# Splitting the attention output on VectorE instead of GpSimd, in a decoder block's self-attention

## Chip, cores and metric

One core of a Trainium2 chip runs the whole program. The metric is the device time of one execution in microseconds (us).

## What is computed

A decoder block over x of 32 batches x 100 tokens x 256 features: self-attention, cross-attention to a context, and a routed mixture of 8 experts, each behind a layer norm and a residual. The change is in the first of the three:

```python
x = x + attn(layernorm(x), wq, wk, wv, wo)
def attn(x, wq, wk, wv, wo):            # 16 heads of 64
    xq, xk, xv = (einsum('bsh,oh->bso', x, w) for w in (wq, wk, wv))
    xq, xk, xv = (t.reshape(32, 16, 100, 64) for t in (xq, xk, xv))
    p = softmax(einsum('bhid,bhjd->bhij', xq, xk) * 64 ** -0.5)
    out = einsum('bhij,bhjd->bhid', p, xv).reshape(32, 100, 1024)
    return einsum('bso,ho->bsh', out, wo)
```

The reshape doesn't transpose: a batch's 100 x 1024 values are 1600 rows of 64, a head is 100 consecutive rows of them, and one token's 1024 outputs are 16 consecutive rows of the heads' results.

## The kernel before

**Quads and rounds.** `self_attention` works through eight quads of four batches (`quad(q, last)` on every engine). A quad has a body, in which TensorE fills the query, key and value projections (`body_fills`), and then rounds r = -1 to 10 (`ROUNDS` = 8 and `TAIL` = 3). A round handles two "groups" (`in_round(r)`), each one batch's four heads. The software pipeline is deep: in round r TensorE computes the scores of round r, the weighted sums (probabilities times values) of round r-2, the transposed scores of round r-1 and their shift by the row maxima (`diag`, L677), and last the transposes of the normalized outputs of round r-2 (L702). In rounds 8 to 10 it mixes in the first projections of the next quad (`AHEAD`).

**Engines.** Each engine has its own instruction stream, in the order of the code, and semaphores between them. In a round ScalarE does the exponentials (`probs`, L368), the four copies of the turned outputs out of PSUM (`turned_part`, L378) and two operand copies. VectorE does the row maxima (L529), the reciprocals and `o_norm` (L537, L541), the residual (L554) and an operand copy (L231). GpSimd does the two `diag` products (L437) and the split below.

**The output projection.** A matmul at full fp32 precision is made of three in the faster `F32R` format (`split3`, L52 to L54): the value is split into leading bits (`hi`) and the rest (`lo`). The turned outputs of a round go from the PSUM tile `ps_ot` by ScalarE into a staging tile `o_part` (two buffers, in the space of `w_stage`, so that the profile names it `w_stage`), and from there GpSimd's `split_outputs` casts them into `o_hi` (L423) and subtracts to get `o_lo` (L425). Its read pattern takes every eighth element of `o_part`, so that in `o_hi[128, 2, NT, S]` each tile `t` holds the 100 tokens side by side:

```python
src = o_part[:, r % 2].rearrange("p g (s t) -> p g t s", t=NT)
```

After every fourth round (`last_round_of_pair`) TensorE projects two batches: 2 x 8 tiles x 3 = 48 matmuls whose stationary operand is `hi[:, t, :]` or `lo[:, t, :]` (128 x 100) and whose moving operand is 256 columns of `wo`. It waits for `o_lo_ready` ahead of them (L683). The first two batches of a quad are projected in round 6 into `ps_p`, the second two in round 10 into `ps_ot`. The first transposes that come after a round's copies wait for `ot_copied_act` (L700), since they overwrite `ps_ot`.

Of the kernel before, what the change touches and what calls it, by code (L numbers as in the profile page):

```python
# [111 lines left out]
def self_attention(nc, c, x, wqkT, wvT, woT, v_dram, xs):  # L112
# [5 lines left out]
    with ExitStack() as ctx:  # L118
        def sb(name, shape, dt=F32):
            return ctx.enter_context(nc.sbuf_tensor(name, shape, dt))  # L120
# [4 lines left out]
        def sem(name):  # L125
            return ctx.enter_context(nc.semaphore(name))
# [23 lines left out]
        probs = sb("probs", [S, 2, GH * S])  # L150
        recip = sb("recip", [S, 2, GH])
        o_norm = sb("o_norm", [S, 2, GH * HD1])
        o_hi = sb("o_hi", [128, 2, NT, S], F32R)
        o_lo = sb("o_lo", [128, 2, NT, S], F32R)
        SQ = S // GB
        o_part = w_stage[:].rearrange("p i k n -> p (i k n)")[:, 0:4 * SQ * NT].rearrange("p (u g c) -> p u g c", u=2, g=2)

        ps_p = [psum(f"ps_p{i}", [128, 512]) for i in range(2)]
        ps_s = [psum(f"ps_s{i}", [128, 512]) for i in range(2)]
# [39 lines left out]
        o_ready = sem("o_ready")  # L199
        ot_ready = sem("ot_ready")  # L200
        ot_copied_act = sem("ot_copied_act")
        o_hi_ready = sem("o_hi_ready")
        o_lo_ready = sem("o_lo_ready")
        y_ready = sem("y_ready")
        x1_ready = sem("x1_ready")

# [57 lines left out]
                ins = copy(out, src[:, odd::2, :])  # L264
            return ins

        def turned_part(r, a, odd):

            src = ps_ot[64 * a:64 * a + 64, 0:4 * S].rearrange("p (g w k two) -> p g w k two", g=2, w=2, two=2)
            dst = o_part[64 * odd:64 * odd + 64, r % 2].rearrange("p g (w a k) -> p g w a k", w=2, a=2)  # L270
            return dst[:, :, :, a, :], src[:, :, :, :, odd]

        block = ctx.enter_context(nc.Block())

# [36 lines left out]
        @block.scalar  # L311
        def _(act):

            for i, w in enumerate((wqkT[:, 0:O1], wqkT[:, O1:2 * O1])):
                act.dma_start(w_stage[:, i], w.rearrange("(k p) n -> p k n", p=128)).then_inc(w_loaded[i], 16)
            for i in range(2):
                act.wait_ge(w_loaded[i], 16)
                act.copy(w_hi[:, i], w_stage[:, i]).then_inc(w_hi_ready, 1)

            def leading_bits(q):  # L320
                for k in range(KD):
                    act.wait_ge(filled, q * FILLS + (k + 1))
                    act.copy(x_hi[:, k], bank(k)[:, 0:QT_TOK]).then_inc(drained_act, 1)

            def heads_out(q, f):
                act.wait_ge(filled, q * FILLS + (PLACE[f] + 1))
                spread(act.copy, f, 0).then_inc(drained_act, 1)

            def values_out(q, f):
                i, v = value_slot(f)  # L330
                act.wait_ge(filled, q * FILLS + (PLACE[f] + 1))
                if i >= 2:
                    act.wait_ge(v_stored[i - 2], q * 16 + 16)
                else:
                    reach(act, v_stored[i + 2], q * 16)
                act.copy(v_tok[0:64, i % 2, 512 * v:512 * (v + 1)], bank(f)[0:64, :]).then_inc(drained_act, 1)

            def round_operands(q, r):
                if r >= 2:
                    act.wait_ge(scores_ready, q * GQ + 2 * (r - 1))  # L340
                pair_keys(act.copy, r, 0).then_inc(k_pair_act, 1)
                act.copy(q_hi[:, r % 2], q_t[:, r // GB, GH * S * (r % GB):GH * S * (r % GB + 1)]
                         ).then_inc(q_hi_ready, 1)

            def quad(q, last):
                for f in body_fills():
                    if f < FV:
                        heads_out(q, f)
                    else:
                        values_out(q, f)  # L350
                act.wait_ge(drained_act, q * FILLS + ROUNDS_FROM)
                act.wait_ge(drained_dve, q * FILLS + ROUNDS_FROM)
                if isinstance(q, int) and q == 0:
                    act.wait_ge(pairs_cleared, 1)
                round_operands(q, 0)
                for r in range(-1, ROUNDS + TAIL):
                    for f in values_in(r):
                        values_out(q, f)
                    if r == ROUNDS and not last:
                        leading_bits(q + 1)  # L360
                    for f in AHEAD.get(r, ()):
                        if not last:
                            heads_out(q + 1, f)
                    for g in in_round(r - 1):
                        act.wait_ge(shifted_ready, q * GQ + (g + 1))
                        if g >= 2:
                            act.wait_ge(pv_ready, q * GQ + (g - 1))
                        act.activation(probs[:, g % 2], ps_t[g % 2][0:S, 0:GH * S], ACT.Exp,  # L368
                                       scale=HD1 ** -0.5).then_inc(probs_ready, 1)
                    for g in in_round(r - 2)[0:1]:  # L370
                        act.wait_ge(ot_ready, q * GQ + (g + 2))
                        if isinstance(q, int) and q == 0 and r - 2 < 2:
                            act.wait_ge(vo_lo_ready, 2)
                        else:
                            act.wait_ge(o_lo_ready, q * ROUNDS + (r - 3))
                        for a in range(2):
                            for odd in range(2):
                                act.copy(*turned_part(r - 2, a, odd)).then_inc(ot_copied_act, 1)  # L378
                    if -1 <= r < ROUNDS - 2:
                        round_operands(q, r + 2)  # L380

            leading_bits(0)
            for f in range(FQ, FQ + 4):
                heads_out(0, f)
            quad(0, False)
            with act.Fori(1, QUADS - 1) as q:
                quad(q, False)
            quad(QUADS - 1, True)

        @block.gpsimd  # L390
        def _(pool):
# [19 lines left out]
            split_weights(0)  # L411
            split_weights(1)

            def split_outputs(q, r):

                s0 = SQ * (r % GB)
                hi, lo = (t[:, :, :, s0:s0 + SQ] for t in (o_hi, o_lo))
                src = o_part[:, r % 2].rearrange("p g (s t) -> p g t s", t=NT)
                pool.wait_ge(ot_copied_act, q * 2 * GQ + 4 * (r + 1))
                if r % GB == 0:  # L420
                    reach(pool, y_ready, q * QUAD + 2 * (r // GB))
                pool.sem_inc(pool_passed, 1)
                pool.tensor_copy(hi, src).then_inc(o_hi_ready, 1)  # L423
                pool.wait_ge(o_hi_ready, q * ROUNDS + (r + 1))
                pool.tensor_tensor(lo, src, hi.bitcast(F32), ALU.subtract).then_inc(o_lo_ready, 1)  # L425

            def quad(q, last):
                if not last:
                    inverse_root(q + 1)
                for r in range(ROUNDS + TAIL):  # L430
                    if r >= 3:
                        split_outputs(q, r - 3)
                    for g in in_round(r):
                        pool.wait_ge(max_ready, q * GQ + (g - g % 2 + 2))
                        if g >= 2:
                            pool.wait_ge(shifted_ready, q * GQ + (g - 1))
                        pool.tensor_tensor(diag[:, g % 2],  # L437
                                           c.neg_ident[0:S, 0:S].unsqueeze(1).to_broadcast([S, GH, S]),
                                           row_max[:, g // 2 % 2, g % 2].unsqueeze(2).to_broadcast([S, GH, S]),
                                           ALU.mult).then_inc(diag_ready, 1)  # L440

            quad(0, False)
            with pool.Fori(1, QUADS - 1) as q:
                quad(q, False)
            quad(QUADS - 1, True)

# [1 line left out]
        def _(dve):  # L448
# [50 lines left out]
            def quad(q, last):  # L499
# [23 lines left out]
                for r in range(-1, ROUNDS + TAIL):  # L523
                    for n, g in enumerate(in_round(r)):

                        dve.wait_ge(scores_ready, q * GQ + (g + 1))
                        if r >= 2:
                            dve.wait_ge(diag_ready, q * GQ + 2 * (r - 1))
                        dve.reduce_max(row_max[:, r % 2, :, 2 * n:2 * n + 2].rearrange("p g h -> p h g"),  # L529
                                       ps_s[n][0:S, :].rearrange("p (h j) -> p h j", h=2)[:, :, 0:2 * S].rearrange(  # L530
                                           "p h (g j) -> p h g j", g=2), AX_X).then_inc(max_ready, 1)
                    for f in values_in(r):
                        values_out(q, f)
                    for g in in_round(r - 2):
# [34 lines left out]
        def _(pe):  # L569
# [25 lines left out]
            def quad(q, last):  # L595
# [24 lines left out]
                for r in range(-1, ROUNDS + TAIL):  # L620
# [59 lines left out]
                    for g in in_round(r - 3):  # L680
                        if last_round_of_pair(r - 3):
                            i = batch_of(g)
                            pe.wait_ge(o_lo_ready, q * ROUNDS + (r - 2))  # L683
                            if i >= 2:
                                pe.wait_ge(x1_ready, q * QUAD + 2)
                            if isinstance(q, int) and q == 0:
                                pe.wait_ge(vo_lo_ready, 2)
                            hi, lo = (t[:, i % 2] for t in (o_hi, o_lo))
                            wo_hi, wo_lo = (w[:, 3].rearrange("p k n -> p (k n)").rearrange(
                                "p (t n) -> p t n", n=D) for w in (w_hi, w_lo))  # L690
                            for t in range(NT):
# [3 lines left out]
                    for g in in_round(r - 2):  # L695
# [1 line left out]
                        if g == 0:  # L697
                            reach(pe, x1_ready, q * QUAD)
                        if g >= 2:
                            pe.wait_ge(ot_copied_act, q * 2 * GQ + 2 * (g - g % 2))  # L700
                        for w in range(2):
                            ins = pe.transpose(ps_ot[:, 2 * S * (g % 2) + S * w:2 * S * (g % 2) + S * (w + 1)],  # L702
                                               o_norm[:, g % 2, 128 * w:128 * (w + 1)], c.ident[0:S, 0:S])
# [1422 lines left out]
```

## Time and profile before

| | us |
|---|---|
| median of 3 runs | 1658.88 (1656.73 to 1659.95) |
| the profiled execution | 1658.88 |
| its span in the trace | 1657.1 |
| TensorE, matmuls (PE) / weight loads (PEld) busy | 1446.5 / 1250.0 |
| VectorE (DVE) / ScalarE (ACT) / GpSimd (POOL) busy | 962.8 / 760.2 / 563.7 |
| self-attention | about 0 to 673 |
| cross-attention, routing and experts | the rest |

In the rows, L12 is line 12 of the kernel, `out<-in` are the tiles, 128x256 is partitions by elements, `x4` merges four instructions. PEld are TensorE's weight loads, which overlap its matmuls. The trace gives a matmul's length with its pipeline's latency, so the distance from one start to the next says more than the length.

### The profile page before, as it was taken

The page shows a single profiled execution, that of the slowest core. Times are in us where ns is not written, and L with a number is a line of the kernel's source. Part 1 is how long each engine was busy: PE and PEld are TensorE (multiplying, and loading weights), DVE is VectorE, ACT ScalarE, POOL GpSimd, SP SyncE. Part 2 cuts the span into 40 slices and gives each one's busy share as a digit, 9 for nine tenths or more (in the row PEclk, how much of TensorE's full clock was granted, in tenths as well). Part 3 has the DMA queues.
Part 4 walks back from the last instruction along what each step waited for, and adds up shares of the span by engine and source line. Part 5 has one row for each costly group of instructions (what it writes and reads, how often), then busy time and mean ns, then how long its engine had stood idle before and what let it go on. Part 6 is the DMA issues. An engine that isn't in the chain of part 4 may idle for free. (4 is left out here: it accounts for less than half of the span.)

```text
span 1657.1 us, 39281 instructions
## 1 busy us (share of the span) xinstructions
PE 1446.5 (87%) x12244; PEld 1250.0 (75%) x12244; DVE 962.8 (58%) x2371; ACT 760.2 (46%) x1830; POOL 563.7 (34%) x692
## 2 busy tenths in 40 slices
PE   4789899999999998479999999999986119999997
PEld 3688878888887877368888888888866118888886
DVE  5547475656566665157777777767653215555553
ACT  4547464655555565035655555555651002222221
POOL 5244353525252617512222222222202443333332
PEclk9899999999999999679999999999995559999999
DMA  5703030303021221387676666767621413555551
GB/s 180 208 2 81 1 79 2 77 13 66 17 62 34 45 44 37 78 216 193 179 198 180 189 186 184 199 176 200 172 73 53 143 57 126 188 184 189 180 182 51
DMA packets 159950, 195.71 MB, mean 118 GB/s; under 512 B 83724, under 2 KB 128307, under 8 KB 159636
## 3 DMA queue, kind: packets, MB, share of 16 engines
q1 hardware_dynamic: 154356, 186.09, 40.6%
q0 software_dynamic: 3968, 6.59, 1.2%
q10 hardware_dynamic: 1568, 2.30, 0.5%
q8 instruction: 32, 0.52, 0.1%
q14 instruction: 26, 0.21, 0.0%
HBM read 138.63 MB, written 58.05 MB: 119 GB/s over the span
## 5 line engine op out<-in xcount | busy, mean ns | idle before, releaser
L1209 DVE TENSOR_REDUCE row_max<-psb_s 100x1 f32<-100x361 f32 x512 | 263.4, 531 | 140.1 <-PE psb_s L1352 134.2
L1101 ACT ACTIVATE probs<-psb_t 121x400 f32<-121x400 f32 (+1 forms) x384 | 190.5, 508 | 115.2 <-PE psb_t L1362 112.5
L1352 PE MATMUL psb_s<-k,q 97*100 97x362 f32 x512 | 185.3, 364 | 15.2 <-DVE row_max L1209 9.4
L437 POOL TENSOR_TENSOR diag<-neg_ident,row_max 100x400 fp32r<-100x400 f32 x128 | 112.2, 898 | 183.0 <-DVE row_max L529 158.2
L1362 PE MATMUL psb_t<-q,k 98*121 98x200 f32 (+1 forms) x768 | 147.5, 274 | 1.9 <-ACT probs L1101 1.7
L2032 PE MATMUL psd_h<-h_in,w_sb 128*128 128x256 f32 x640 | 144.2, 384 | 1.4 <-ACT h_in L1898 1.4
L2040 PE MATMUL psd_y<-w_sb,hid 128*128 128x256 f32 x640 | 144.5, 379 | 0.0
L2032 PEld LDWEIGHTS psd_h<-h_in,w_sb 128*128 128x128 f32 x640 | 123.5, 193 | 19.0 <-issue 1.8
L2040 PEld LDWEIGHTS psd_y<-w_sb,hid 128*128 128x128 f32 x640 | 120.1, 190 | 15.5
L1362 PEld LDWEIGHTS psb_t<-q,k 98*121 98x121 f32 (+1 forms) x768 | 125.4, 184 | 6.1 <-ACT probs L1101 2.7
L1352 PEld LDWEIGHTS psb_s<-k,q 97*100 97x100 f32 x512 | 85.7, 168 | 41.5 <-DVE row_max L1209 27.2
L1913 ACT ACTIVATE hid<-psd_h,b_sb 128x256 f32<-128x256 f32 x100 | 47.4, 474 | 147.0 <-PE psd_h L2032 147.0
L378 ACT COPY w_stage<-ps_ot 64x200 f32<-64x200 f32 x256 | 81.8, 320 | 65.8 <-PE ps_ot L702 60.9
L1375 PE MATMUL psb_o<-probs,v_ext 121*32 121x100 f32 (+1 forms) x3072 | 92.5, 253 | 0.0
L1873 POOL DMA_INDIRECT out<-res,token x40 | 40.9, 1022 | 151.1 <-DVE res L2000 145.0
L264 ACT COPY q_t<-ps_p 64x200 f32<-64x200 f32 x112 | 57.2, 511 | 73.1 <-PE ps_p L54 72.2
L423 POOL CAST o_hi<-w_stage 128x400 fp32r<-128x400 f32 x64 | 59.1, 924 | 88.1 <-ACT w_stage L378 88.1
L52 PE MATMUL ps_p<-x_lo,w_hi 128*128 128x400 f32 x224 | 82.6, 369 | 4.7 <-DVE q_t L264 0.2
L1898 ACT ACTIVATE h_in<-psd_x,bet,gam 128x256 f32<-128x256 f32 x40 | 20.4, 561 | 139.6 <-PE psd_x L2012 139.6
L529 DVE TENSOR_REDUCE row_max<-ps_s 100x4 f32<-100x400 f32 x128 | 67.6, 571 | 28.4 <-PE ps_s L633 27.9
L425 POOL TENSOR_TENSOR o_lo<-w_stage,o_hi 128x400 fp32r<-128x400 f32 x64 | 82.4, 1287 | 5.1
L368 ACT ACTIVATE probs<-ps_t 100x400 f32<-100x400 f32 x128 | 57.6, 501 | 55.5 <-PE ps_t L677 55.5
(226 smaller groups left out, 3604.6 us busy)
## 6 DMA issues: line engine op xcount, KB each, us to landing
w_sb<-in_w SPq DMA_DIRECT2D x40, 1024.0 KB, 7.6
packed_keys<-k_st SPq DMA_DIRECT2D x32, 724.0 KB, 3.5
k<-packed_keys SPq DMA_DIRECT2D x64, 362.0 KB
v_rows<-v_tok SPq DMA_DIRECT2D x32, 400.0 KB
v_ext<-v_rows SPq DMA_DIRECT2D x32, 400.0 KB
q<-packed_queries SPq DMA_DIRECT2D x64, 200.0 KB
k<-packed_keys SPq DMA_DIRECT2D x64, 181.0 KB
c_t<-in_contextT SPq DMA_DIRECT2D x32, 361.0 KB, 4.6
```

The costliest lines, as they stand in the source:

```text
L52: pe.matmul(out, hi_l, lo_r, start=first, stop=False)
L378: act.copy(*turned_part(r - 2, a, odd)).then_inc(ot_copied_act, 1)
L425: pool.tensor_tensor(lo, src, hi.bitcast(F32), ALU.subtract).then_inc(o_lo_ready, 1)
L437: pool.tensor_tensor(diag[:, g % 2], c.neg_ident[0:S, 0:S].unsqueeze(1).to_broadcast([S, GH, S]), row_max[:, g // 2 % 2, g % 2].unsqueeze( ...
L529: dve.reduce_max(row_max[:, r % 2, :, 2 * n:2 * n + 2].rearrange("p g h -> p h g"), ps_s[n][0:S, :].rearrange("p (h j) -> p h j", h=2)[:, ...
L1101: act.activation(probs[0:KT[kt], u % 2, kt], ps_t[i % 2][0:KT[kt], 0:4 * S], ACT.Exp, scale=HD2 ** -0.5).then_inc(probs_ready, 1)
L1209: dve.reduce_max(row_max[:, p, h:h + 1], ps_s[h % 2][0:S, 0:S2], AX_X).then_inc(max_ready, 1)
L1352: pe.matmul(ps_s[h % 2][0:S, 0:S2E], q2[0:97, p, u, g, S * a:S * (a + 1)], k2[0:97, p, u, g], start=True, stop=True).then_inc(scores_ready, 1)
L1362: ins = pe.matmul(ps_t[i % 2][0:n, 2 * S * g:2 * S * (g + 1)], k2[:, p, u, g, rows], q2[:, p, u, g], start=True, stop=True)
L1375: ins = pe.matmul(ps_o[32 * h:32 * (h + 1), S * u:S * (u + 1)], v_ext[0:n, p, kt, 4 * u + h, :], probs[0:n, u % 2, kt, S * h:S * (h + 1)], ...
L2032: ins = pe.matmul(ps_h[f % 4][:, 0:T], c.w1_sb[:, p, k, 128 * f:128 * (f + 1)], h_in[:, p, k], start=(k == 0), stop=(k == KD - 1))
L2040: ins = pe.matmul(ps_y[t][:, 0:D], hid[:, f, 128 * t:128 * (t + 1)], c.w2_sb[:, p, f, :], start=(f == 0), stop=(f == NF - 1))
```

## The change

The split of the attention output into `o_hi` and `o_lo` leaves GpSimd. ScalarE's four copies write `o_hi` directly (the copy rounds to the format), and VectorE makes `o_lo` in four subtractions a round, out of `ps_ot` and `o_hi`, right behind the maxima of the next round. The staging tile goes. `o_hi` and `o_lo` now keep the order in which the copies write them; the projection picks the tokens of tile `t` with a step of eight elements. The transposes and the projection wait for VectorE's semaphore `ot_copied_dve`. GpSimd keeps `diag` and the inverse roots, and its first quad no longer stands outside of the loop.

```diff
--- before.py
+++ after.py
@@ -150,10 +150,8 @@
-        o_hi = sb("o_hi", [128, 2, NT, S], F32R)
-        o_lo = sb("o_lo", [128, 2, NT, S], F32R)
-        SQ = S // GB
-        o_part = w_stage[:].rearrange("p i k n -> p (i k n)")[:, 0:4 * SQ * NT].rearrange("p (u g c) -> p u g c", u=2, g=2)
+        o_hi = sb("o_hi", [128, 2, ROWS // 2], F32R)
+        o_lo = sb("o_lo", [128, 2, ROWS // 2], F32R)
@@ -199,8 +197,7 @@
-        o_hi_ready = sem("o_hi_ready")
-        o_lo_ready = sem("o_lo_ready")
+        ot_copied_dve = sem("ot_copied_dve")
@@ -264,11 +261,13 @@
-        def turned_part(r, a, odd):
+        def turned_part(g, a, odd):
 
             src = ps_ot[64 * a:64 * a + 64, 0:4 * S].rearrange("p (g w k two) -> p g w k two", g=2, w=2, two=2)
-            dst = o_part[64 * odd:64 * odd + 64, r % 2].rearrange("p g (w a k) -> p g w a k", w=2, a=2)
-            return dst[:, :, :, a, :], src[:, :, :, :, odd]
+            base = quarter_of(g) * GH * S // 2
+            hi, lo = (t[64 * odd:64 * odd + 64, :, base:base + GH * S // 2].rearrange(
+                "p g (w a k) -> p g w a k", w=2, a=2)[:, :, :, a, :] for t in (o_hi, o_lo))
+            return src[:, :, :, :, odd], hi, lo
@@ -369,13 +368,12 @@
                     for g in in_round(r - 2)[0:1]:
                         act.wait_ge(ot_ready, q * GQ + (g + 2))
-                        if isinstance(q, int) and q == 0 and r - 2 < 2:
-                            act.wait_ge(vo_lo_ready, 2)
-                        else:
-                            act.wait_ge(o_lo_ready, q * ROUNDS + (r - 3))
+                        if g == 2 * GB:
+                            act.wait_ge(y_ready, q * QUAD + 2)
                         for a in range(2):
                             for odd in range(2):
-                                act.copy(*turned_part(r - 2, a, odd)).then_inc(ot_copied_act, 1)
+                                src, hi, _ = turned_part(g, a, odd)
+                                act.copy(hi, src).then_inc(ot_copied_act, 1)
@@ -411,36 +409,19 @@
-            def split_outputs(q, r):
-
-                s0 = SQ * (r % GB)
-                hi, lo = (t[:, :, :, s0:s0 + SQ] for t in (o_hi, o_lo))
-                src = o_part[:, r % 2].rearrange("p g (s t) -> p g t s", t=NT)
-                pool.wait_ge(ot_copied_act, q * 2 * GQ + 4 * (r + 1))
-                if r % GB == 0:
-                    reach(pool, y_ready, q * QUAD + 2 * (r // GB))
-                pool.sem_inc(pool_passed, 1)
-                pool.tensor_copy(hi, src).then_inc(o_hi_ready, 1)
-                pool.wait_ge(o_hi_ready, q * ROUNDS + (r + 1))
-                pool.tensor_tensor(lo, src, hi.bitcast(F32), ALU.subtract).then_inc(o_lo_ready, 1)
-
             def quad(q, last):
...
@@ -529,6 +510,14 @@
                                            "p h (g j) -> p h g j", g=2), AX_X).then_inc(max_ready, 1)
+                    for g in in_round(r - 3)[0:1]:
+                        if g == 2 * GB:
+                            dve.wait_ge(y_ready, q * QUAD + 2)
+                        for a in range(2):
+                            dve.wait_ge(ot_copied_act, q * 2 * GQ + (2 * g + 2 * a + 2))
+                            for odd in range(2):
+                                src, hi, lo = turned_part(g, a, odd)
+                                dve.tensor_tensor(lo, src, hi.bitcast(F32), ALU.subtract).then_inc(ot_copied_dve, 1)
                     for f in values_in(r):
@@ -680,12 +669,12 @@
                             i = batch_of(g)
-                            pe.wait_ge(o_lo_ready, q * ROUNDS + (r - 2))
+                            pe.wait_ge(ot_copied_dve, q * 2 * GQ + 2 * (2 * (r - 3) + 2))
...
-                            hi, lo = (t[:, i % 2] for t in (o_hi, o_lo))
+                            hi, lo = (t[:, i % 2, :].rearrange("p (s t) -> p t s", t=NT) for t in (o_hi, o_lo))
@@ -697,7 +686,7 @@
                         if g >= 2:
-                            pe.wait_ge(ot_copied_act, q * 2 * GQ + 2 * (g - g % 2))
+                            pe.wait_ge(ot_copied_dve, q * 2 * GQ + 2 * (g - g % 2))
```

In GpSimd's `quad` the loop over rounds with `split_outputs` becomes one over groups, with the same wait, product and increment for each.

## Rows read from the trace of the kernel before

**Rows 1.** The page, part 1: busy time, share of the span, instructions.
```profile
PE 1446.5 (87%) x12244; PEld 1250.0 (75%) x12244; DVE 962.8 (58%) x2371; ACT 760.2 (46%) x1830; POOL 563.7 (34%) x692
```

**Rows 2.** Busy time by stretches: one quad; PE, PEld, DVE, ACT, POOL, clock, DMA.
```profile
200.00:280.00 80.00, 74.69 (x593) 64.59 (x592) 50.24 (x119) 47.25 (x110) 32.62 (x34) 1.00 0.18 41
```

**Rows 3.** Waits in 140 to 600 us: total, times, longest, in us.
```profile
PE ps_p L52 <- POOL o_lo L425: 10.0, 6, 1.7
```

**Rows 4.** TensorE in order of time, one quad: start, length, [idle before <-releaser].
```profile
235.64 0.69 PE L633 MATMUL ps_s<-k_pair,q_hi 128*100 128x256 f32 x4
236.17 0.84 PE L651 MATMUL ps_o<-v_ext,probs 100*100 100x65 f32 x8
...
238.53 0.61 PE L677 MATMUL ps_t<-diag,ones_r 100*100 100x400 f32 x2
238.98 0.51 PE L702 MATMUL ps_ot<-ident,o_norm 100*128 100x100 f32 x4
239.26 0.69 PE L633 MATMUL ps_s<-k_pair,q_hi 128*100 128x256 f32 x4
...
245.78 0.61 PE L677 MATMUL ps_t<-diag,ones_r 100*100 100x400 f32 x2
248.06 0.36 PE L52 MATMUL ps_p<-w_lo,o_hi 128*100 128x256 f32 x1 [1.68 <-POOL o_lo L425]
...
253.71 0.28 PE L54 MATMUL ps_p<-w_hi,o_hi 128*100 128x256 f32 x1
...
257.45 0.50 PE L702 MATMUL ps_ot<-ident,o_norm 100*128 100x100 f32 x4
...
258.02 0.78 PEld L651 LDWEIGHTS ps_o<-v_ext,probs 100*100 100x100 f32 x8 [0.26 <-ACT probs L368]
...
270.93 0.36 PE L52 MATMUL ps_ot<-w_lo,o_hi 128*100 128x256 f32 x1 [2.35 <-POOL o_lo L425]
```

**Rows 5.** VectorE in order of time, the same quad.
```profile
236.14 1.06 DVE L529 TENSOR_REDUCE row_max<-ps_s 100x4 f32<-100x400 f32 x2 [0.86 <-PE ps_s L633]
237.11 0.17 DVE L537 RECIPROCAL recip<-ps_o 100x4 f32<-100x4 f32 x1
...
237.97 0.42 DVE L541 TENSOR_TENSOR o_norm<-ps_p,recip 100x256 f32<-100x256 f32 x1
...
256.54 0.42 DVE L541 TENSOR_TENSOR o_norm<-ps_p,recip 100x256 f32<-100x256 f32 x1
...
267.53 1.02 DVE L264 COPY q_t<-ps_p 64x200 f32<-64x200 f32 x2 [0.38 <-PE ps_p L54]
```

**Rows 6.** GpSimd in order of time, the same quad.
```profile
236.39 1.67 POOL L437 TENSOR_TENSOR diag<-neg_ident,row_max 100x400 fp32r<-100x400 f32 x2
...
240.26 1.68 POOL L437 TENSOR_TENSOR diag<-neg_ident,row_max 100x400 fp32r<-100x400 f32 x2
```

**Rows 7.** ScalarE in order of time, the same quad.
```profile
262.39 1.35 ACT L378 COPY w_stage<-ps_ot 64x200 f32<-64x200 f32 x4
```

**Rows 8.** Groups by shape: busy us, mean ns of one, idle before.
```profile
L529 DVE TENSOR_REDUCE row_max<-ps_s 100x4 f32<-100x400 f32 x96 | 50.7, 571 | 21.1 <-PE ps_s L633 20.8
...
L264 DVE COPY q_t<-ps_p 64x200 f32<-64x200 f32 x78 | 39.8, 510 | 8.4 <-PE ps_p L54 7.9
...
L541 DVE TENSOR_TENSOR o_norm<-ps_o,recip 100x256 f32<-100x256 f32 x48 | 20.4, 424 | 1.6
...
L378 ACT COPY w_stage<-ps_ot 64x200 f32<-64x200 f32 x192 | 61.4, 320 | 49.0 <-PE ps_ot L702 45.3
...
L264 ACT COPY q_t<-ps_p 64x200 f32<-64x200 f32 x78 | 39.8, 510 | 59.4 <-PE ps_p L54 58.8
...
L423 POOL CAST o_hi<-w_stage 128x400 fp32r<-128x400 f32 x64 | 59.1, 924 | 88.1 <-ACT w_stage L378 88.1
...
L1005 POOL CAST c_hi<-c_t 128x722 fp32r<-128x722 f32 x32 | 25.1, 785 | 158.7 <-PE psb_p L54 145.3 <-issue 13.4
...
L405 POOL CAST w_hi<-w_stage 128x2048 fp32r<-128x2048 f32 x2 | 3.8, 1901 | 3.8 <-DMA w_stage<-in_wvT 3.8
```

More of the change, by code:

```diff
@@ L429, in quad @@
                     inverse_root(q + 1)
[L430 to L443, printed above, removed]
+                for g in range(GQ):
+                    pool.wait_ge(max_ready, q * GQ + (g - g % 2 + 2))
+                    if g >= 2:
+                        pool.wait_ge(shifted_ready, q * GQ + (g - 1))
+                    pool.tensor_tensor(diag[:, g % 2],
+                                       c.neg_ident[0:S, 0:S].unsqueeze(1).to_broadcast([S, GH, S]),
+                                       row_max[:, g // 2 % 2, g % 2].unsqueeze(2).to_broadcast([S, GH, S]),
+                                       ALU.mult).then_inc(diag_ready, 1)
+            with pool.Fori(0, QUADS - 1) as q:
                 quad(q, False)
```

## Prediction, made before the result

> **What bounds the kernel now.** I read the page first: TensorE is busy 87% of the span, no other engine above 58% [rows 1]. The change touches only self-attention, eight "quads" (groups of four batches). The table by stretches shows for one of them that TensorE is busy 74.7 of 80 us, VectorE 50, GpSimd 33 [rows 2]. So I asked what TensorE waits for there. Its only large waits are for `o_lo` of GpSimd, one ahead of the first half of each quad's output projection and one ahead of the second [rows 3]; in the time-ordered view they are 1.68 and 2.35 us. That view also gives the rhythm: a round of the attention loop takes 239.26 - 235.64 = 3.62 us and shows no gap, so here TensorE is the bound [rows 4]. In VectorE's view of the same round the reader is to see slack: the last `o_norm` ends at 237.97 + 0.42 = 238.39, and the transposes that need it start at 238.98 [rows 4, 5]. GpSimd has none: two `diag` products, a cast and a subtraction fill 236.39 to 240.26 = 3.87 us against 3.62, so it falls behind round by round and ends late [rows 6].
>
> **Part 1, the split leaves GpSimd.** 64 casts and 64 subtractions go, nearly all of it beside TensorE's work. What was on the path is the tail of the last split. First half of a quad: the projection started at 248.06; without the wait it would follow the `diag` matmul of 245.78 by the 0.45 us that the transposes follow it by in other rounds (238.53 to 238.98), so at 246.23 [rows 4]. VectorE's new subtractions of that round end some 3.0 us after the round's scores start (0.50 + 0.97 + 1.54, below), the projection's place is 3.35 us after them. Gain 1.83 us a quad.
>
> **Part 2, ScalarE.** Its four copies a round stay (1.35 us for four, [rows 7]) and only change their target, from the staging tile to `o_hi`; element order and runs are as before. I cost that at nothing: the copies lie beside TensorE's next scores and weighted sums, and only the subtractions, queued behind the maxima, wait for them. Without this cover each late copy would cost its 0.34 us.
>
> **Part 3, four subtractions a round on VectorE,** 64x200 out of PSUM, queued between the maxima and the reciprocals. No row has this form. Length: 256 elements from PSUM take 424 ns, 400 take 571, so about 1.02 ns an element and 424 - 57 = 367 ns for 200 [rows 8]. Do neighbours overlap? Two maxima of 571 ns take 1.06 us together, so 0.08 us overlap; two copies that write different halves of the partitions, 510 ns each, take 1.02, no overlap [rows 5, 8]. The new ones alternate halves (`64 * a`, `64 * odd`), like the copies: 4 x 0.367 + 0.08 = 1.54 us. Bounds: 4 x 0.28 = 1.12 with overlap, 4 x 0.51 = 2.04 by the copies' length. I take 1.54, as the halves alternate.
>
> The Trainium skill ("VectorE: DVE Perf Modes", section "Two Vector instructions with no wait between them") says that an instruction starting in another quadrant of partitions than the last one is held until the earlier ones have finished. The pair of copies agrees.
>
> On the path: the round closes a loop, from scores to the start of the maxima 0.50, maxima 0.97, reciprocals and `o_norm` 1.28, then transposes, then the next scores 0.28 later. The slack is 238.98 - 238.39 = 0.59, less 0.06 for the signal (the projection of 248.06 started 0.05 after GpSimd's end). A round that is short of slack grows by 1.54 - 0.53 = 1.01 us. That holds in rounds 3, 4 and 5: +3.0 us a quad. What stands behind the subtractions on VectorE is `o_norm`, and TensorE waits for it.
>
> **Part 4, the second half of a quad.** Round 7: `o_norm` ends at 256.96, the transposes start at 257.45; now 256.96 + 1.54 + 0.06 = 258.56, so 1.11 late. 0.26 of that vanishes, as TensorE waited that long for `probs` anyway. Later rounds have fillers (projections of the next quad), and there the chain runs from ScalarE to VectorE. Its copies of round 6 end at 263.74, some 0.96 later now: 264.70. Behind them half a split 0.75, `o_norm` 1.28, the four head copies 2.1, the last split 1.5, the signal 0.06: the projection starts at 270.39 where it was 270.93 [rows 4, 5, 7]. So the second half gives 0.54 us, its own lateness included.
>
> Order of the engines alone: 3.0 - 1.83 - 0.54 = +0.65 us a quad, +5 us over eight.
>
> **Part 5, the layout of `o_hi` and `o_lo`.** GpSimd's cast also sorted the elements, so that each weight tile `hi[:, t, :]` was contiguous. Now it is every eighth element, 32 bytes apart, in all 96 weight loads of a quad. No row shows a strided weight load. What rows show of far-apart accesses in SBUF: GpSimd's cast reading with this very step, 400 elements, 924 ns, where contiguous casts of 722 and 2048 elements take 785 and 1901, which is 0.84 ns an element and 515 for 400: +1.02 ns an element. ScalarE writing 64 bytes apart takes 510 ns against 320 for the same 200 elements, +0.95; VectorE 510 against about 367, +0.7 [rows 8]. Each ends at 1.75 to 1.86 ns an element.
>
> The Trainium skill ("Advanced Engine Details and Errata", section "SBUF Cachelines") says that SBUF is kept in 16-byte lines and that an access to another line each time costs speed. Those three rows agree; by it the total would be near 1709, without it 1664.
>
> What the step does to TensorE: a load of 100 columns takes at most 0.84/8 = 0.105 us today, where only 65 columns move (236.17); in the projection it hides behind 256 moving columns, with (253.71 - 248.06)/47 = 0.120 us from matmul to matmul [rows 4]. Bounds: 0, if the strided load stays under 0.120; 0.186 us a matmul, +0.066, by the slowest of the three. I take 1.78 ns a column, 0.178 us, +0.058, since three engines out of three pay. 96 x 0.058 = 5.6 us a quad, 44.5 us over eight.
>
> **Sum.** The profiled execution took 1658.88 us (span 1657.1), which is also the median. 1658.9 + 5 + 44.5 = 1708.4.
>
> **Rivals.**
> *The weight loads run at full speed.* For it: TensorE moves 256 columns in under 0.120 us, 0.47 ns each, so its reads are not limited as those of the slower engines are. Against: the three other engines. Then only +5: 1664. The Trainium skill ("TensorE: Matmul & The Clock Gate", section "LDWEIGHTS (loading the stationary operand)") gives the time of a load by its number of columns alone; by it 1664 too. No row here tests that for a stride.
> *Faster: full-speed loads, and subtractions that overlap.* A split is then 1.12. Rounds 3 to 5 grow by 0.6 (1.8 a quad), the first half still gives 1.83, the second 1.45, as round 7 is only 0.69 late and the last split ends near 269.4: -1.5 us a quad, -12: 1647. It decides from a split under about 1.35 us, and only if the 0.120 stays.
> *VectorE is worse.* A split of 2.04 adds 0.5 in each of four rounds and 0.25 more behind the copies, 2.2 us a quad, 18 us: 1726 with the slow loads.
> *The sum of parts 1 to 4 is nought.* If GpSimd's lateness was all that mattered and `o_norm` comes in time (a slack of 1.5 us, against the 0.59 read), the time falls by 8 x 4.0 = 32 us. I give it no chance of its own: the rows of VectorE exclude it.
>
> **Numbers.** Slow loads 0.58 (1695 to 1722 by themselves); full-speed loads with held subtractions 0.26 (1658 to 1670); faster 0.12; VectorE worse 0.04. The range 1645 to 1722 leaves out about 0.1 in all. A change under about 0.2%, 3.3 us, can't be told from none here. Slower: 0.58 + 0.04 + 0.15 of the second case (its +5 is just over the bound) = 0.77; same, the rest of that case, 0.11; faster 0.12.
>
> **What would show it.** In the trace after: the step between projection matmuls, 0.120 or near 0.18 us; the 64x200 subtraction near 367 ns and four in about 1.5; rounds 3 to 5 at 4.6 us with TensorE waiting for `o_norm`; the wait ahead of the first projection gone, that ahead of the second about 0.9 us. The prediction is wrong above all if the step stays at 0.120, and next if `o_norm` comes in time.

## The result, and the profile after

| | before | after |
|---|---|---|
| median, us | 1658.14 (1656.73 to 1659.95, 4 runs) | 1718.32 (1717.52 to 1718.98, 4 runs) |
| profiled execution, us | 1658.88, span 1657.1 | 1719.54, span 1717.6 |

The ratio is 1.0362 (1.0344 to 1.038): the change costs 60 us, 10 more than the 1708.4 forecast. The page, part 1, of the kernel after, answers [rows 1]:

```profile
PE 1512.1 (88%) x12244; PEld 1299.5 (76%) x12244; DVE 1057.3 (62%) x2627; ACT 763.3 (44%) x1830; POOL 426.4 (25%) x564
```

GpSimd lost 137 us of work and VectorE took on 94. By themselves these sums say little about the time, since neither engine fills the span (25% and 62%). The reader is to see TensorE: the same 12244 matmuls are busy for 66 us more.

So I took one whole quad, from the residual addition that ends one (`x_all<-ps_ot`) to the same addition of the next. First the table by stretches of the kernel before (columns: stretch, length, busy time and number of instructions of PE, PEld, DVE, ACT, POOL, granted clock, DMA share, GB/s), over four quads:

```profile
198.57:277.01 78.44, 73.26 (x586) 63.47 (x585) 48.73 (x115) 45.77 (x106) 32.62 (x34) 1.00 0.19 42
277.01:356.78 79.77, 74.58 (x586) 64.78 (x585) 48.69 (x114) 45.73 (x106) 32.61 (x34) 0.98 0.19 41
356.78:438.21 81.43, 76.26 (x586) 66.47 (x585) 48.64 (x115) 45.75 (x106) 32.58 (x34) 0.96 0.18 40
438.21:516.55 78.34, 73.20 (x586) 63.41 (x585) 48.60 (x115) 45.69 (x106) 32.59 (x34) 1.00 0.19 42
```

and the same view of the kernel after, over two:

```profile
213.45:299.82 86.37, 82.03 (x586) 70.44 (x585) 60.46 (x147) 46.15 (x106) 15.39 (x18) 1.00 0.17 38
299.82:386.23 86.41, 82.08 (x586) 70.40 (x585) 60.51 (x146) 46.21 (x106) 15.39 (x18) 1.00 0.17 38
```

At equal clock a quad grew by 86.37 - 78.44 = 7.93 us. Eight times that is 63.4, while the last quad's addition moved from 672.47 to 730.77, by 58.3 us. The rows show where the 5 us went. In this execution two quads of before had a granted clock of 0.98 and 0.96, as means of stretches at 2.4 GHz and some at the lower level, and took 1.3 and 3.0 us longer than the quad of 78.44 us; three of their four projections ran at 0.148 to 0.153 us a matmul instead of 0.120. Of the quads of after only the last had a lower clock (0.94), and so had the last of before (0.96). Most of the rest is the first quad, whose addition moved by 6.9 us only (120.06 to 126.94). Behind the last quad the two kernels are the same and take 984.6 and 986.8 us; these 2.2 us make up the 60.5 by which the span grew.

TensorE in order of time, the kernel after, one quad; it answers [rows 4] (start, length, idle time before and its releaser in brackets):

```profile
246.89 0.69 PE L622 MATMUL ps_s<-k_pair,q_hi 128*100 128x256 f32 x4
...
250.84 0.84 PE L691 MATMUL ps_ot<-ident,o_norm 100*128 100x100 f32 x4 [0.46 <-DVE o_norm L530]
251.62 0.71 PE L622 MATMUL ps_s<-k_pair,q_hi 128*100 128x256 f32 x4
...
256.40 0.71 PE L622 MATMUL ps_s<-k_pair,q_hi 128*100 128x256 f32 x4
...
261.15 0.71 PE L622 MATMUL ps_s<-k_pair,q_hi 128*100 128x256 f32 x4
...
264.06 0.61 PE L666 MATMUL ps_t<-diag,ones_r 100*100 100x400 f32 x2
264.51 0.39 PE L52 MATMUL ps_p<-w_lo,o_hi 128*100 128x256 f32 x1
...
273.52 0.36 PE L54 MATMUL ps_p<-w_hi,o_hi 128*100 128x256 f32 x1
...
278.02 0.86 PE L691 MATMUL ps_ot<-ident,o_norm 100*128 100x100 f32 x4 [0.52 <-DVE o_norm L530]
278.72 0.84 PE L640 MATMUL ps_o<-v_ext,probs 100*100 100x65 f32 x8
...
290.23 0.46 PE L52 MATMUL ps_ot<-w_lo,o_hi 128*100 128x256 f32 x1 [1.03 <-DVE o_lo L520]
```

What the reader is to see: rounds of 4.73, 4.78 and 4.75 us instead of 3.62, each with a wait for `o_norm`; no wait ahead of the first projection and 1.03 us ahead of the second; and a projection of 48 matmuls that takes (273.52 - 264.51)/47 = 0.192 us a matmul instead of 0.120.

The weight loads by shape, the kernel after, 140 to 600 us (busy us, mean ns of one, idle before):

```profile
L54 PEld LDWEIGHTS ps_p<-w_hi,o_hi 128*100 128x100 f32 x80 | 23.1, 289 | 0.0
```

and the same group of the kernel before, whose mean holds the two quads at a lower clock (in 440 to 600 us, at 1.00, it is 165 ns):

```profile
L54 PEld LDWEIGHTS ps_p<-w_hi,o_hi 128*100 128x100 f32 x96 | 16.4, 171 | 0.0
```

VectorE in order of time, the kernel after, one of those rounds, with one copy of the round before them; it answers [rows 5]:

```profile
246.06 0.37 DVE L228 CAST k_pair<-k_t 64x400 fp32r<-64x400 f32 x1
...
251.27 0.90 DVE L228 CAST k_pair<-k_t 64x400 fp32r<-64x400 f32 x1
252.21 1.06 DVE L510 TENSOR_REDUCE row_max<-ps_s 100x4 f32<-100x400 f32 x2
253.29 1.55 DVE L520 TENSOR_TENSOR o_lo<-ps_ot,o_hi 64x200 fp32r<-64x200 f32 x4
254.87 0.18 DVE L526 RECIPROCAL recip<-ps_o 100x4 f32<-100x4 f32 x1
...
255.64 0.42 DVE L530 TENSOR_TENSOR o_norm<-ps_p,recip 100x256 f32<-100x256 f32 x1
```

The chain is closed: `o_norm` ends at 256.06, the next scores start at 256.40, the next maxima at 256.95. GpSimd in order of time, the same round; it answers [rows 6]:

```profile
250.28 1.67 POOL L419 TENSOR_TENSOR diag<-neg_ident,row_max 100x400 fp32r<-100x400 f32 x2 [1.95 <-PE ps_t L666]
255.03 1.67 POOL L419 TENSOR_TENSOR diag<-neg_ident,row_max 100x400 fp32r<-100x400 f32 x2 [3.08 <-PE ps_t L666]
```

It now waits 3.08 us between the products, where it had been the engine without slack.

### The profile page after: what moved, and what is told of

Its sections match the earlier page's. It is cut to its first block and busy times, and to the rows that moved or that the text cites. A ratio compares the mean times of both kernels' runs of the same rounds, so it can differ in the third digit from the quotient of the medians.

```text
span 1717.6 us, 39303 instructions
## 1 busy us (share of the span) xinstructions
PE 1512.1 (88%) x12244; PEld 1299.5 (76%) x12244; DVE 1057.3 (62%) x2627; ACT 763.3 (44%) x1830; POOL 426.4 (25%) x564
## 5 line engine op out<-in xcount | busy, mean ns | idle before, releaser
L376 ACT CAST o_hi<-ps_ot 64x200 fp32r<-64x200 f32 x256 | 82.1, 321 | 100.1 <-PE ps_ot L691 95.2
L520 DVE TENSOR_TENSOR o_lo<-ps_ot,o_hi 64x200 fp32r<-64x200 f32 x256 | 93.1, 364 | 21.7 <-ACT o_hi L376 14.5
L52 PE MATMUL ps_p<-x_lo,w_hi 128*128 128x400 f32 x224 | 83.0, 370 | 4.7 <-DVE q_t L261 0.5
L1364 PEld LDWEIGHTS psb_o<-probs,v_ext 121*32 121x32 f32 (+1 forms) x3072 | 64.4, 110 | 21.9 <-issue 13.7
L54 PE MATMUL ps_p<-x_hi,w_hi 128*128 128x400 f32 x224 | 77.6, 346 | 0.0
```

The lines of the kernel that those rows point to most:

```text
L52: pe.matmul(out, hi_l, lo_r, start=first, stop=False)
L54: return pe.matmul(out, hi_l, hi_r, start=False, stop=last)
L376: act.copy(hi, src).then_inc(ot_copied_act, 1)
L520: dve.tensor_tensor(lo, src, hi.bitcast(F32), ALU.subtract).then_inc(ot_copied_dve, 1)
L1364: ins = pe.matmul(ps_o[32 * h:32 * (h + 1), S * u:S * (u + 1)], v_ext[0:n, p, kt, 4 * u + h, :], probs[0:n, u % 2, kt, S * h:S * (h + 1)], ...
```

## Experiments

I left open three questions: whether the step in the weight tiles alone makes the slow projection, whether the four subtractions alone make the slow rounds, and whether the gain from GpSimd was there at all.

### The step alone, in the order of before

```diff
-                hi, lo = (t[:, :, :, s0:s0 + SQ] for t in (o_hi, o_lo))
-                src = o_part[:, r % 2].rearrange("p g (s t) -> p g t s", t=NT)
+                hi, lo = (t[:].rearrange("p g t s -> p g (t s)")[:, :, NT * s0:NT * (s0 + SQ)] for t in (o_hi, o_lo))
+                src = o_part[:, r % 2]
...
-                            hi, lo = (t[:, i % 2] for t in (o_hi, o_lo))
+                            hi, lo = (t[:, i % 2].rearrange("p t s -> p (t s)").rearrange("p (s t) -> p t s", t=NT)
+                                      for t in (o_hi, o_lo))
```

> The kernel before, with GpSimd's split writing o_hi and o_lo in the order of the staging tile (contiguous reads and writes), and the projection picking its tiles with the step of 32 bytes; the result is the same. VectorE has nothing new. Theory (the step costs TensorE, 0.191 - 0.120 us at each of 768 matmuls, 55 us): step between projection matmuls 0.19 us. GpSimd's cast should fall from 924 to about 515 ns and its subtraction from 1287 to about 960, which takes some 2.3 us a quad from the two waits, 19 us: total about 1694. Rival (the 0.191 us comes from VectorE and ScalarE writing o_hi and o_lo, not from the step): 0.120 us between matmuls, total about 1640.

Measured: 1692.95 us, ratio 1.0222 (1.0194 to 1.025). GpSimd in order of time, this kernel:

```profile
246.36 0.52 POOL L423 CAST o_hi<-w_stage 128x400 fp32r<-128x400 f32 x1
246.96 1.05 POOL L425 TENSOR_TENSOR o_lo<-w_stage,o_hi 128x400 fp32r<-128x400 f32 x1
```

Its weight loads by shape, 140 to 600 us:

```profile
L54 PEld LDWEIGHTS ps_p<-w_hi,o_hi 128*100 128x100 f32 x96 | 27.7, 289 | 0.0
```

The step of 32 bytes alone, with GpSimd still doing the split, gives the same 289 ns loads and, at a granted clock of 1.00, 0.194 us from matmul to matmul, where the kernel after has 0.193 (means over the 47 steps of a projection; the 0.191 that the expectations name leaves out its first step, which is longer). 768 matmuls (96 in each of eight quads) by 0.193 - 0.120 = 0.073 us would be 56 us. The kernel lost 35, since GpSimd, spared the sorting, won most of the difference: its cast took 517 ns instead of 924, and the waits ahead of the two projections fell from 1.68 and 2.35 us to 0.21 and 1.75, 16.6 us over eight quads. The last 4 us or so have no experiment of their own; they are about what the two slower quads of before lost (4.3).

### After, without the step

```diff
-                            hi, lo = (t[:, i % 2, :].rearrange("p (s t) -> p t s", t=NT) for t in (o_hi, o_lo))
+                            hi, lo = (t[:, i % 2, :] for t in (o_hi, o_lo))
...
-                                             lo[:, t, :], wo_hi[:, t, :], wo_lo[:, t, :], t == 0, t == NT - 1)
+                                             lo[:, 100 * t:100 * t + 100], wo_hi[:, t, :], wo_lo[:, t, :], t == 0, t == NT - 1)
```

(and `hi` likewise). The projection now multiplies other tokens than the reference asks for; the number and the shapes of the instructions stay.

> The changed kernel, but the projection reads tile t as columns 100t to 100t+99, contiguous. It multiplies the wrong tokens; all instructions and waits stay. Theory: 0.120 us between projection matmuls, 55 us less, total about 1663, so +5 against before, rounds 3 to 5 still 4.76 us long. Rival (order of VectorE is the greater part): the time stays above 1690. Rival (writers disturb the loads): 0.19 us stays, 1718.

Measured: 1663.2 us, ratio 1.0037 (1.0022 to 1.0052). The load takes 165 ns, the step between matmuls is 0.120 us again, and the rounds stay at 4.70, 4.82 and 4.72 us. The change without its step is the rival of full-speed loads, at its 1664. The step of 32 bytes therefore costs 1718.3 - 1663.2 = 55 us, against 768 x 0.073 = 56 worked out from the matmuls.

### Steps of 8, 16 and 12 bytes

The last kernel with its tiles read in other steps; like it, each reads other elements of `o_hi` and `o_lo` than the reference asks for:

```diff
-                            lo[:, 100 * t:100 * t + 100]
+                            lo[:, 80 * t:80 * t + 199:2]   # 8 bytes
+                            lo[:, 70 * t:70 * t + 298:3]   # 12 bytes
+                            lo[:, 50 * t:50 * t + 397:4]   # 16 bytes
```

> As the kernel without step, but every second element, 8 bytes apart (tile t from column 80t; wrong tokens, and columns read more than once). If the cost goes by 16-byte lines and two accesses to a line are enough: 0.120 us between matmuls and about 1663. If each byte of distance costs: about 0.14 us, 1677. If any step costs all: 0.19 us, 1718.

> As above, every fourth element, 16 bytes apart (tile t from column 50t). If the cost goes by 16-byte lines: another line each time, as with 32 bytes: 0.19 us and about 1718. If it takes a larger distance (32 bytes): 0.120 us and 1663.

> As the kernel without step, every third element, 12 bytes apart (tile t from column 70t). 100 columns then lie on 75 lines of 16 bytes. If each new line costs about 1.9 ns: 0.143 us for a load, above the 0.120 us between matmuls, 768 x 0.023 = 18 us, about 1680. If only a stretch with every access on a line of its own is slow: 1662.

The weight loads by shape of the kernels with 4, 8, 12 and 16 bytes, one fence each:

```profile
L54 PEld LDWEIGHTS ps_p<-w_hi,o_hi 128*100 128x100 f32 x96 | 15.8, 165 | 0.0
```

```profile
L54 PEld LDWEIGHTS ps_p<-w_hi,o_hi 128*100 128x100 f32 x96 | 16.4, 170 | 0.0
```

```profile
L54 PEld LDWEIGHTS ps_p<-w_hi,o_hi 128*100 128x100 f32 x96 | 21.6, 225 | 0.0
```

```profile
L54 PEld LDWEIGHTS ps_p<-w_hi,o_hi 128*100 128x100 f32 x80 | 22.5, 282 | 0.0
```

In the table a load is the mean of all three lines (L52 to L54), and matmul to matmul the mean over the 47 steps of a quad's second projection, at a granted clock of 1.00:

| step, bytes | load, ns | matmul to matmul, us | time, us | ratio |
|---|---|---|---|---|
| 4 | 165 | 0.120 | 1663.2 | 1.0037 (1.0022 to 1.0052) |
| 8 | 170 | 0.120 | 1661.18 | 1.0033 (1.0015 to 1.0051) |
| 12 | 225 | 0.140 | 1678.44 | 1.0132 (1.0094 to 1.017) |
| 16 | 280 | 0.187 | 1711.82 | 1.0334 (1.0295 to 1.0372) |
| 32 | 288 | 0.193 | 1718.32 | 1.0362 (1.0344 to 1.038) |

From 16 to 32 bytes almost nothing is added, from 4 to 16 nearly all. 100 columns at 16 bytes touch 100 lines of 16 bytes, at 12 bytes 75: 0.187/100 = 1.87 ns and 0.140/75 = 1.87 ns a line, and at 32 bytes 0.193/100 = 1.93. At 8 bytes the same rate gives 50 lines and 0.094 us, which lies under the 0.120 of the moving columns and is not seen. The Trainium skill ("Advanced Engine Details and Errata", section "SBUF Cachelines") says that SBUF is kept in 16-byte lines and that changing the line with each access costs speed; these five kernels agree for TensorE's weight loads, which took 165 and 170 ns with two or more columns to every line and 225 to 288 beyond that. The Trainium skill ("TensorE: Matmul & The Clock Gate", section "LDWEIGHTS (loading the stationary operand)") gives the load's time by the number of columns: with 100 columns in every row here, the measurement decides against that once the step passes 8 bytes.

### One subtraction instead of four

From the kernel without the step: only the last of the four is done, and the projection reads `o_hi` in the place of `o_lo`, so that three quarters of `o_lo` are left out.

```diff
-                        for a in range(2):
-                            dve.wait_ge(ot_copied_act, q * 2 * GQ + (2 * g + 2 * a + 2))
-                            for odd in range(2):
-                                src, hi, lo = turned_part(g, a, odd)
-                                dve.tensor_tensor(lo, src, hi.bitcast(F32), ALU.subtract).then_inc(ot_copied_dve, 1)
+                        dve.wait_ge(ot_copied_act, q * 2 * GQ + (2 * g + 4))
+                        src, hi, lo = turned_part(g, 1, 1)
+                        dve.tensor_tensor(lo, src, hi.bitcast(F32), ALU.subtract).then_inc(ot_copied_dve, 4)
```

> As the kernel without step (1663), but of the four subtractions a round only the last stays, and the projection reads o_hi in the place of o_lo; three quarters of o_lo are left out. Theory (VectorE's split of 1.55 us is on the path of rounds 3, 4, 5 and 7 and ends the wait ahead of the second projection): 0.36 us fits into the slack of 0.53, so rounds 3 to 5 go back from 4.76 to 3.62 us, both waits ahead of the projections go, 3.8 us a quad below before, 30 us: about 1628. Rival (VectorE's subtractions are hidden, the rounds got long by the waits for ot_copied_dve as such): rounds stay near 4.7 us and the time at 1663.

Measured: 1629.42 us, ratio 0.983 (0.9801 to 0.986). TensorE in order of time, the scores of four rounds:

```profile
222.63 0.70 PE L620 MATMUL ps_s<-k_pair,q_hi 128*100 128x256 f32 x4
...
226.54 0.71 PE L620 MATMUL ps_s<-k_pair,q_hi 128*100 128x256 f32 x4
...
230.18 0.70 PE L620 MATMUL ps_s<-k_pair,q_hi 128*100 128x256 f32 x4
...
234.08 0.71 PE L620 MATMUL ps_s<-k_pair,q_hi 128*100 128x256 f32 x4
```

Rounds are 3.64 to 3.91 us instead of 4.7 to 4.8, and no projection waits more than 0.4 us. So it is the length of VectorE's work ahead of `o_norm` that made the rounds long, and not the new semaphore. This also bounds the gain that the change aims at: with a layout and a queue that cost nearly nothing, the split's absence from GpSimd is worth 1658 - 1629 = 29 us. The other three subtractions of each round cost 1663.2 - 1629.4 = 34 us, and the step 55: -29 + 34 + 55 = +60. (These are differences along one row of kernels, so they add up by construction.)

### Four subtractions in the same half of the partitions

From the kernel without the step: all four are made from the last quarter, out of one half of the partitions and into the same half. The other quarters of `o_lo` are left out, and again the projection reads `o_hi` in its place.

```diff
-                            dve.wait_ge(ot_copied_act, q * 2 * GQ + (2 * g + 2 * a + 2))
+                            dve.wait_ge(ot_copied_act, q * 2 * GQ + (2 * g + 4))
                             for odd in range(2):
-                                src, hi, lo = turned_part(g, a, odd)
+                                src, hi, _ = turned_part(g, 1, 1)
+                                n = 2 * a + odd
+                                lo = o_lo[64:128, :, 200 * n:200 * n + 200].rearrange(
+                                    "p g (w a k) -> p g w a k", w=2, a=2)[:, :, :, 1, :]
```

> As the one with a single subtraction, but all four are made, every one from the same half of the partitions into the same half (the last quarter four times over, into four places; the other three are left out). Theory (neighbours that alternate halves don't overlap, neighbours on the same half do): start to start 0.28 instead of 0.39 us, four in about 1.2 instead of 1.55, rounds 3 to 5 near 4.35 us, 12 us below before, about 1646. Rival (a subtraction out of PSUM takes its 0.36 us whatever stands ahead of it): four in 1.5 us, 1663.

Measured: 1660.22 us, ratio 1.0015 (0.9995 to 1.0034), where 1646 was expected. VectorE in order of time, this kernel:

```profile
232.72 1.22 DVE L523 TENSOR_TENSOR o_lo<-ps_ot,o_hi 64x200 fp32r<-64x200 f32 x4 [0.34 <-ACT o_hi L376]
237.22 1.22 DVE L523 TENSOR_TENSOR o_lo<-ps_ot,o_hi 64x200 fp32r<-64x200 f32 x4
...
264.12 1.22 DVE L523 TENSOR_TENSOR o_lo<-ps_ot,o_hi 64x200 fp32r<-64x200 f32 x4 [0.91 <-ACT o_hi L376]
```

The local expectation held: four take 1.22 us instead of 1.55, at 366 ns each against 364. The total did not, and a good part of that is my edit, which makes every split wait for all four of ScalarE's copies at once. The rounds came out at 4.68, 4.50 and 4.39 us, of which the first includes 0.34 us of that waiting. In the second half of a quad the split of 264.12 starts 1.39 us after ScalarE's copies do (262.73), where in the kernel after it started 0.69 us after them (283.70 and 283.01), so that the stretch from the weighted sums of round 7 to the second projection got longer, 11.83 us against 11.51. These two waits alone are 0.34 + 0.32 us a quad, 5 us in all. So this run shows how subtractions follow each other, but not how far below before the overlap alone would bring the time.

### Shortening the tail where it is

The waits that the change removes are tails of a split. They can be shortened in the kernel before, with its layout. In the last round of a pair of batches GpSimd splits one batch and then the other, and the projection of the first waits for the first half alone:

```diff
+                if r % GB == GB - 1:
+                    n = q * 2 + (r // GB + 1)
+                    pool.tensor_copy(hi[:, 0], src[:, 0]).then_inc(half_hi, 1)
+                    pool.wait_ge(half_hi, n)
+                    pool.tensor_tensor(lo[:, 0], src[:, 0], hi[:, 0].bitcast(F32), ALU.subtract).then_inc(half_lo, 1)
...
-                            pe.wait_ge(o_lo_ready, q * ROUNDS + (r - 2))
+                            if i % 2 == 0:
+                                pe.wait_ge(half_lo, q * 2 + ((r - 3) // GB + 1))
+                            else:
+                                pe.wait_ge(o_lo_ready, q * ROUNDS + (r - 2))
```

> The kernel before, with GpSimd's split of the last round ahead of a projection made per batch: cast and subtraction of the first batch (about 0.56 + 0.69 us), then of the second, and the projection of the first batch starts on the first. The result is the same. Theory (the waits of 1.68 and 2.35 us are the tail of the split, and all else is TensorE's own time): each shorter by 0.9 us, 1.8 a quad, 14.6 us less: about 1643. Rival (something else ends those waits, or the second batch's split comes late): less than 5 us.

Measured: 1638.48 us, ratio 0.9891 (0.9862 to 0.9919), 19 us less where 14.6 was expected. At a granted clock of 1.00 a quad takes 76.67 us (191.91 to 268.58) instead of 78.44, which is 14.2 us over eight; the other 5 are about what the two slower quads of before lost. Then, on top, ScalarE's copies of round 7 go ahead of its second head copy for the next quad:

```diff
-                    for f in AHEAD.get(r, ()):
-                        if not last:
-                            heads_out(q + 1, f)
+                    ahead = () if last else AHEAD.get(r, ())
+                    late = ahead[1:] if r == ROUNDS + 1 else ()
+                    for f in ahead[:len(ahead) - len(late)]:
+                        heads_out(q + 1, f)
...
+                    for f in late:
+                        heads_out(q + 1, f)
```

> As the split by halves, and ScalarE's copies of round 7 stand ahead of its second head copy in round 9 and not behind it. The result is the same. Theory: they start at ot_ready, 0.7 us sooner, and the wait ahead of the second projection falls by that: 5 us more, about 1638. Rival (the head copy that is now later becomes what VectorE or TensorE waits for): no gain over the split by halves.

Measured: 1636.03 us, ratio 0.9862 (0.9836 to 0.9888). The waits of this kernel, 140 to 600 us (total, times, longest), against [rows 3]:

```profile
PE ps_ot L52 <- POOL o_lo L432: 5.7, 6, 1.1
PE ps_p L52 <- POOL o_lo L432: 4.7, 6, 0.8
```

and the line of the kernel before that [rows 3] doesn't have:

```profile
PE ps_ot L52 <- POOL o_lo L425: 14.1, 6, 2.3
```

The table by stretches, one quad of it:

```profile
192.06:268.19 76.13, 73.26 (x586) 63.46 (x585) 48.69 (x115) 45.74 (x106) 33.39 (x38) 1.00 0.19 43
```

TensorE's work is that of before, 73.26 us to the hundredth; only its idle time fell, from 5.18 to 2.87 us. This version beats both kernels, before by 1.4%. What the second edit adds to the first is not settled by the times, whose intervals overlap; in the trace it took the longest second wait from 1.5 to 1.1 us and a quad from 76.67 to 76.13.

## Why the prediction was right, and where it was off

Per quad, in us, from the rows above against [rows 4]:

| term | forecast | measured |
|---|---|---|
| start of the first projection after the scores of its round (Part 1) | -1.83 | 3.36 instead of 5.18: -1.82 |
| rounds 3, 4, 5 (Part 3) | +3.0 | 261.15 - 246.89 = 14.26 instead of 10.86: +3.4 |
| round 7, scores to weighted sums (Part 4) | +0.85 | 278.72 - 274.01 = 4.71 instead of 3.90: +0.81 |
| from there to the second projection (Part 4) | -1.39 | 11.51 instead of 12.91: -1.40 |
| 96 matmuls of the projections, to the next scores and to the addition (Part 5) | +5.6 | 9.50 and 9.59 instead of 6.06 and 6.08: +6.95 |
| sum | +6.2 | +7.94 |

**Part 1** held to 0.01 us. The first wait went, but with little to spare: VectorE's last subtraction ends 3.23 us after the scores (262.83 + 1.55 - 261.15), 0.13 us ahead of the projection, where the forecast had 0.35.

**Part 2** held: ScalarE's four copies take 1.36 us instead of 1.35 (321 ns each against 320), so the new target cost nothing.

**Part 3** held in kind and in its two disputed choices. The subtraction takes 364 ns (367 worked out), and four that alternate halves take 1.55 us (1.54), without overlap. The rule of the Trainium skill that the prediction cited ("VectorE: DVE Perf Modes", section "Two Vector instructions with no wait between them"), by which an instruction that starts in another quadrant is held, agrees: four from and to one half took 1.22. The size of a round was 0.13 us too small. I took the maxima at 0.50 us after the scores and 0.97 us long; they start at 0.55 to 0.59 and the subtractions 1.08 after them, and the reciprocals and `o_norm` give back 0.09 (254.87 to 256.06 is 1.19 us, not 1.28). The later start of the maxima comes from VectorE's `k_pair` copy, which took 0.83 to 0.90 us in these rounds, where it overlaps GpSimd's `diag` (251.27 lies in 250.28 + 1.67), and 0.37 in the round before them (246.06), where it stood alone. As the last thing ahead of the maxima it delays them. I had not given it a term: in the kernel before it grows as long beside GpSimd's work (1.01 us at 242.04), but slack follows it there. In each of these rounds the copy ends 0.21 to 0.22 us after GpSimd's products do (250.28 + 1.67 = 251.95 and 251.27 + 0.90 = 252.17; 256.70 and 256.92). That fits a copy that is held until GpSimd is done; no run tested it by itself.

**Part 4** held: round 7 and the second half both came within 0.04 us, and the wait ahead of the second projection was 1.03 us where about 0.9 was named. In the second half two smaller misses cancel: ScalarE's copies of round 6 end 0.73 us later after round 7's scores than before (284.36 - 274.01 against 263.74 - 254.12), not 0.96, and from there to the projection it takes 5.87 us, not 5.69.

**Part 5** is the term that was mis-sized. The mechanism, a strided weight load that no longer hides behind 256 moving columns, was right; its size was forecast at 0.178 us a matmul and measured 0.193, outside the upper bound of 0.186. Over 768 matmuls that is 44.5 us forecast against 55. The rows it was taken from were those of slower engines, at 1.75 to 1.86 ns an element; TensorE pays 1.87 a line at 12 and 16 bytes and 1.93 at 32, just past the slowest of them, so nothing of its faster reading was left over.

With 0.073 in place of 0.058 the sum is 1658.9 + 5 + 56 = 1719.9, against 1718.3. That it then fits so well is partly luck: it lacks the 0.4 us a quad of Part 3, some 3 us, and it doesn't know of the two slower quads of before, which took 4.3 us off the difference. Parts 1 to 4 by themselves, +5 in the forecast, are the kernel without the step: 1663.2 - 1657.7 = +5.5.

**The rivals.** Full-speed loads was the right price for the wrong case: 1664 worked out, 1663.2 in the kernel without the step. The faster rival needed full-speed loads and overlapping subtractions, and the change had neither (0.193 us a matmul; four subtractions in 1.55 us). The kernel that was given both took 1660, not 1647, but with waits of its own of some 5 us, so what that case is worth stays open. The rival in which `o_norm` comes in time, minus 32 us, is what one subtraction instead of four comes near to (-29); the queue behind VectorE's subtractions is what stood in the way.

## What to carry to other kernels

A layout that one engine sorts for another is work with a price at both ends: before it moves, work out what the reader pays for the unsorted form, and count it where the reader is the bound. A weight load is hidden only as long as its pace, here about 1.87 ns for each 16-byte line that it touches, stays under that of the moving columns beside it (0.120 us for 256), so look at the lines of a stationary tile as well as at its columns. And where the bound engine waits for the tail of a split, shorten the tail (half of it first, or its inputs earlier) before giving the work to an engine whose queue stands in the bound one's loop.

## What the runs showed of the hardware

- Weight loads of 100 columns took 165, 170, 225, 280 and 288 ns at steps of 4, 8, 12, 16 and 32 bytes, and paced the matmuls (256 moving columns) at 0.120, 0.120, 0.140, 0.187 and 0.193 us.
- A VectorE copy 64x400 from SBUF to SBUF took 0.37 us alone and 0.83 to 0.90 beside a GpSimd product, with its end 0.21 to 0.22 us after the product's. The `o_norm` products at 250.27 and 250.82, which read PSUM beside the same product, stayed at 0.42. The Trainium skill ("SBUF — State Buffer", section "Terms") says that VectorE and GpSimd share one pair of ports under an exclusive lock, held for a whole instruction, and that the loser is fully blocked; the ends of the copy agree.
- VectorE instructions of 364 to 366 ns followed each other at (1.55 - 0.364)/3 = 0.395 us when their halves of the partitions alternated, and at (1.22 - 0.366)/3 = 0.285 us when they stayed in one.
- GpSimd's cast of 400 elements took 924 ns when it sorted at a step of 32 bytes, and 517 in order; the subtraction that follows it fell from 1.29 us to 1.04.
